# First attention of a fused block: row scores and transposed scores, compact projections, and a head pair as two 64-row tiles

## What was changed

Queries and keys are projected once, compact (16 rows a head), and split into a high and a low part (units C); a product with a 0/1 matrix (PICK) spreads them into the 64 rows of a head (units RK and RQ), with the mask row as before. Scores are made twice. By rows, for the maximum alone: the two heads of a pair are two products over 64 rows each, into two banks, and one VectorE instruction reduces both banks. The negated maxima are transposed (M) and sent by DMA into a further row of the queries (MAX_ROW), whose partner in the keys is one. Transposed, with keys on the partitions: one product of 512 columns gives both heads of a pair for 128 keys with the maximum already subtracted, the exponential writes it to SBUF, and it is the operand of the product by values as it stands. A column of ones in the values gives the sums; they are spread (B), inverted and multiplied in after the product. All is unrolled over 192 slots for 16 quads of heads, with batch b+1's projections as side units in the slots of batch b, in bank 7. The f32 pick matrices (1 MB) are a new load, and the weights of the first recurrent block load later.

```diff
+QUADS = B * H0 // 4
+T_END = 12 * QUADS
+S_AHEAD, AV_LAG = 20, 5
+FIRST_SLOT, LAST_SLOT = -40, T_END + 10
+def side_units():
+    out = []
+    for b in range(B):
+        at = 48 * (b - 1)
+        out += [(at + 9 + k, "C", b, k) for k in range(4)]
+        out += [(at + 21 + k, "V", b, k) for k in range(3)]
+        for g in range(HP0):
+            slot = at + 13 + 12 * (g // 2) + 4 * (g % 2)
+            out += [(slot, "RK", b, g), (slot + 2, "RQ", b, g)]
+    for q in range(QUADS):
+        out += [(12 * q - 6, "M", q, 0), (12 * q + 20, "B", q, 0)]
+    return sorted(out)
+SIDE = side_units()
+SIDE_AT = {x[0]: k for k, x in enumerate(SIDE)}
...
+            def max_rows(q):
+                sp.wait_ge(p_side_act, DONE[PLACE["M", q, 0]][1])
+                m = q % 4
+                for h in range(2):
+                    at = RS0 * h + MAX_ROW
+                    sp.dma_start(QS[at:at + 1, h, 2 * m:2 * m + 2, :].bitcast(F32), MT[q % 2][4 * h:4 * h + 4, :].bitcast(F32)).then_inc(ld_max, 16)
...
             def perceiver():
...
+                def side(k):
+                    _, kind, b, i = SIDE[k]
+                    before = k - (4 if k < N_EARLY else 1)
+                    if k == N_EARLY:
+                        before = max(j for j in range(k) if j % 4 == 3)
+                    if before >= 0:
+                        who, count = DONE[before]
+                        pe.wait_ge(side_done[who], count)
+                    bank = PS[:, 4 + k % 4 if k < N_EARLY else 7, :]
+                    if kind == "C":
+                        ct, late = i // 2, i % 2
+                        if i == 0:
                             pe.wait_ge(ld_kw, 16)
+                            pe.wait_ge(ld_h0, 32 * (b + 1))
+                        if i == 1:
+                            pe.wait_ge(ld_qw, 16)
+                        cols = slice(TC, KEYS0) if late else slice(0, TC)
+                        for c in range(CT):
+                            ins = mm(bank[:, 0:T if late else TC], KW[:, c, ct * P:(ct + 1) * P], HTOK[:, c, cols], start=c == 0, stop=c == CT - 1)
+                        if late:
+                            for c in range(CT):
+                                ins = mm(bank[:, T:2 * T], QW[:, c, ct * P:(ct + 1) * P], HTOK[:, c, cols], start=c == 0, stop=c == CT - 1)
+                    elif kind == "V":
+                        pe.wait_ge(ld_l0, 32)
+                        for kt in (2 * i, 2 * i + 1):
+                            for c in range(CT):
+                                ins = mm(bank[:, (kt % 2) * E:(kt % 2 + 1) * E], HTOK[:, c, kt * P:(kt + 1) * P], VW[:, c, :],
+                                         start=c == 0, stop=c == CT - 1)
+                    elif kind == "RK":
+                        ct, j = i // 4, i % 4
+                        pe.wait_ge(side_done["dve"], DONE[PLACE["C", b, 2 * ct + 1]][1])
+                        pe.wait_ge(p_pick, 1)
+                        pe.wait_ge(p_mask, 1)
+                        mm(bank, PICK_KH[:, j], KQ[0][:, ct, 0:TC], start=True, stop=False)
+                        mm(bank, PICK_KL[:, j], KQ[1][:, ct, 0:TC], start=False, stop=False)
+                        ins = mm(bank, MASK_ROWS_R, MASKB[:, b * TC:(b + 1) * TC], start=False, stop=True)
+                    elif kind == "RQ":
+                        ct, j = i // 4, i % 4
+                        for at, cols, high, low in ((0, slice(TC, KEYS0), PICK_KH, PICK_KL), (T, slice(KEYS0, KEYS0 + T), PICK_QH, PICK_QL)):
+                            mm(bank[:, at:at + T], high[:, j], KQ[0][:, ct, cols], start=True, stop=False)
+                            ins = mm(bank[:, at:at + T], low[:, j], KQ[1][:, ct, cols], start=False, stop=True)
+                    elif kind == "M":
+                        pe.wait_ge(ld_const, N_CONST)
+                        pe.wait_ge(p_mm, b + 1)
+                        ins = pe.transpose(bank[0:8, 0:P], MXC[b % 2], IDENT)
+                    else:
+                        pe.wait_ge(p_ave, b + 1)
+                        ins = mm(bank[:, 0:T], SUM0, AVE[b % 2], start=True, stop=True)
+                    ins.then_inc(p_side, 1)
+                def row_scores(n):
+                    b, g, u = n // 24, n % 24 // 3, n % 3
+                    if u == 0:
+                        if n == 0:
+                            pe.wait_ge(p_zero, 1)
+                        for kind in ("RK", "RQ"):
+                            who, count = DONE[PLACE[kind, b, g]]
+                            pe.wait_ge(side_done[who], count)
+                    if n >= 2:
+                        pe.wait_ge(p_mx, n - 1)
+                    for qt in (u,) if u < 2 else range(2):
+                        for h in range(2):
+                            rows = slice(h * RS0, (h + 1) * RS0)
+                            bank, keys = PS[:, 2 * (n % 2) + h, :], KS[rows, g, 0:TC]
+                            if u == 2:
+                                bank, keys = bank[:, qt * T:(qt + 1) * T], KS[rows, g, TC:KEYS0]
+                            ins = mm(bank, QS[rows, h, g, qt * P:(qt + 1) * P], keys, start=True, stop=True)
+                    ins.then_inc(p_s, 1)
+                def column_scores(t):
+                    q, kt, r = t // 12, t % 12 // 2, t % 2
+                    g = 2 * (q % 4) + r
+                    if t % 12 == 0:
+                        pe.wait_ge(ld_max, 32 * (q + 1))
+                    if t == 0:
+                        for who in ("act", "dve"):
+                            pe.wait_ge(side_done[who], max(c for w, c in DONE[:N_EARLY] if w == who))
+                    if t >= 2:
+                        pe.wait_ge(p_exp, t - 1)
+                    mm(PS[:, 4 + t % 2, :].rearrange("p (h n) -> p h n", h=2), KS[:, g, kt * P:(kt + 1) * P], QS[:, :, g, :],
+                       start=True, stop=True).then_inc(p_st, 1)
+                def by_values(c):
+                    q, kt = c // 6, c % 6
+                    b, m = q // 4, q % 4
+                    if kt == 0:
+                        if m == 0:
+                            pe.wait_ge(side_done["act"], DONE[PLACE["V", b, 2]][1])
+                        if q:
+                            pe.wait_ge(p_ave, q)
+                    pe.wait_ge(p_exp, 2 * c + 2)
+                    for j in range(4):
+                        head = 4 * m + j
+                        ins = mm(PS[R0 * j:R0 * j + R0, 6, 0:T], VB[b % 2][:, kt, head * R0:(head + 1) * R0],
+                                 PT0[c % 4][:, j // 2, (j % 2) * T:(j % 2 + 1) * T], start=kt == 0, stop=kt == KT0 - 1)
+                    ins.then_inc(p_av, 1)
+                for t in range(FIRST_SLOT, LAST_SLOT):
+                    if 0 <= t < T_END:
+                        column_scores(t)
+                    n, odd = divmod(t + S_AHEAD, 2)
+                    if not odd and 0 <= n < 24 * B:
+                        row_scores(n)
+                    c, odd = divmod(t - AV_LAG, 2)
+                    if not odd and 0 <= c < 6 * QUADS and c % KT0:
+                        for k in range(c - (c % KT0 == 1), c + 1):
+                            by_values(k)
+                    if t in SIDE_AT:
+                        side(SIDE_AT[t])
+                pe.wait_ge(ld_l0, 32)
+                pe.wait_ge(p_mx, 24 * B)
...
+                def low(k):
+                    _, _, b, i = SIDE[k]
+                    ct, late = i // 2, i % 2
+                    dve.wait_ge(p_high, 4 * b + i + 1)
+                    bank = PS[:, 4 + k % 4 if k < N_EARLY else 7, :]
+                    parts = ((TC, 0, T, "k_b"), (KEYS0, T, T, "q_b")) if late else ((0, 0, TC, "k_b"),)
+                    for to, at, n, bias in parts:
+                        ins = dve.scalar_tensor_tensor(KQ[1][:, ct, to:to + n], bank[:, at:at + n], cv(bias, ct),
+                                                       KQ[0][:, ct, to:to + n].bitcast(F32), ALU.add, ALU.subtract)
+                    ins.then_inc(p_side_dve, 1)
+                def latent_rows(k):
+                    g = SIDE[k][3]
+                    dve.wait_ge(p_side, k + 1)
+                    bank = PS[:, 4 + k % 4 if k < N_EARLY else 7, :]
+                    dve.tensor_scalar(KS[:, g, TC:KEYS0], bank[:, 0:T], cv("k_one"), None, ALU.add)
+                    for h in range(2):
+                        rows = slice(h * RS0, (h + 1) * RS0)
+                        ins = dve.tensor_scalar(QS[rows, h, g, :], bank[rows, T:2 * T], cv("q_one")[rows], None, ALU.add)
+                    ins.then_inc(p_side_dve, 1)
+                def row_max(n):
+                    b, g, u = n // 24, n % 24 // 3, n % 3
+                    q, r = 4 * b + g // 2, g % 2
+                    dve.wait_ge(p_s, n + 1)
+                    banks = PS[:, 2 * (n % 2):2 * (n % 2) + 2, :]
+                    out = MX[q % 2].rearrange("p k (h r t) -> p k h r t", h=2, r=2)
+                    if u < 2:
```

(164 more changed lines are left out.)

150 lines of the change are left out of this document (36 added, 114 removed).

## What the kernel has to compute

```python
# per batch b; q from x, keys and values from [context; x], 512 + 256 = 768 of them
q = x @ q_w + q_b                       # 16 heads x 16
k, v = split(concat(ctx, x) @ kv_w + kv_b)
scores = q @ k.T / 16                   # masked context keys: -1e30
p = softmax(scores, axis=-1)            # over 768 keys
x = x + (p @ v) @ out_w + out_b         # then rmsnorm and an MLP
```

## Where the time went without the edit

| what | value |
|---|---|
| time, median of 3 | 2188.52 us (2183.76 to 2189.13) |
| span of the profiled execution | 2177.4 us |
| first attention: first matmul to the issue of the next weights, behind the last product by values | 11.3 to 441.5 us |
| TensorE / VectorE / ScalarE / GpSimd busy over the span | 1937.1 / 1458.0 / 1019.3 / 633.3 us |

### Profiler output for the unedited kernel

The page is one execution under the profiler, slowest core; times in us unless marked ns, Lnnn a source line. Parts: engine busy times, 40 slices in busy tenths (PEclk is TensorE's granted clock), DMA queues, the critical chain, the costliest instruction groups (busy, mean ns, idle before and its releaser), DMA issues.

```text
span 2177.4 us, 35355 instructions
## 1 busy us (share of the span) xinstructions
PE 1937.1 (89%) x11576; PEld 1511.0 (69%) x11576; DVE 1458.0 (67%) x3322; ACT 1019.3 (47%) x2198; POOL 633.3 (29%) x1134
## 2 busy tenths in 40 slices
PE   7888888887977797778999999998799999999969
PEld 4656565655435433547888898887688988888856
DVE  4848484822596459655887788887477888877850
ACT  3747474731301320144555555555355555555531
POOL 2515151500042004211334334332143343343220
PEclk9999999999997899878999999999799999999989
DMA  4000000012001100110000000000000000000010
GB/s 186 9 15 0 14 0 0 0 39 96 0 0 39 39 0 1 39 60 16 13 21 19 7 19 19 12 10 13 17 21 8 20 19 12 19 19 7 3 39 20
DMA packets 17950, 48.65 MB, mean 22 GB/s; under 512 B 2132, under 2 KB 8407, under 8 KB 15959
## 3 DMA queue, kind: packets, MB, share of 16 engines
q1 hardware_dynamic: 17880, 47.74, 6.6%
HBM read 46.68 MB, written 1.05 MB: 22 GB/s over the span
## 4 chain that ended last, share of the span: by engine, by line
PE 49%; DVE 5%; issue 3%; ACT 2%; POOL 0%; DVEq 0%; ACTq 0%
PE psum L778 38%; PE psum L815 4%; PE psum L488 1%; PE psum L480 1%; ACT arena L1446 1%; DVE a_probs_low L1220 1%; DVE small L1169 1%; PE psum L467 1%; PE psum L596 0%; PE psum L879 0%; PE psum L735 0%; DVE x_by_token L1194 0%; DVE arena L951 0%; PE psum L902 0%; PE psum L605 0%
## 5 line engine op out<-in xcount | busy, mean ns | idle before, releaser
L1541 POOL TENSOR_TENSOR arena<-arena,small 128x32 f32<-128x32 f32 x256 | 61.8, 241 | 701.9 <-DVE small L1181 701.9
L1446 ACT ACTIVATE arena<-psum,small 128x512 f32<-128x512 f32 x256 | 175.8, 687 | 131.6 <-DVE small L1175 129.3
L778 PE MATMUL psum<-a_probs_high,a_values_high 128*128 128x256 f32 x512 | 147.1, 287 | 36.3 <-issue 21.6
L1220 DVE TENSOR_TENSOR a_probs_low<-psum,a_probs_high 128x512 fp32r<-128x512 f32 x256 | 176.1, 688 | 1.6 <-ACT a_probs_high L1470 1.6
L1169 DVE TENSOR_REDUCE small<-psum 128x1 f32<-128x512 f32 x256 | 174.2, 680 | 3.7 <-PE psum L778 3.7
L1542 POOL TENSOR_SCALAR arena<-arena,small 128x480 f32<-128x480 f32 x256 | 171.8, 671 | 0.0
L1437 ACT ACTIVATE a_keys_high<-psum,arena 128x512 fp32r<-128x512 f32 x128 | 88.3, 690 | 161.2 <-PE psum L778 161.2
L815 PE MATMUL psum<-selections,arena 128*128 128x128 f32 x1024 | 154.7, 274 | 0.0
L1638 POOL TENSOR_TENSOR arena<-arena 128x1024 f32<-128x1024 f32 x32 | 70.0, 2188 | 286.9 <-DVE arena L1095 286.9
L1470 ACT ACTIVATE a_probs_high<-psum 128x512 fp32r<-128x512 f32 x256 | 151.9, 593 | 3.0 <-PE psum L815 1.5
L1340 ACT ACTIVATE arena<-psum,small 128x768 f32<-128x768 f32 x128 | 115.6, 903 | 65.3 <-DVE small L1003 65.0
(11 more groups left out here) (225 smaller groups left out, 5351.0 us busy)
## 6 DMA issues: line engine op xcount, KB each, us to landing
arena<-in_wp SPq DMA_DIRECT2D x32, 257.0 KB, 2.6
arena<-in_w SPq DMA_DIRECT2D x4, 1024.0 KB, 6.3
ctx_by_channel<-in_wqt SPq DMA_DIRECT2D x2, 2048.0 KB, 11.2
ctx_by_channel<-in_wof SPq DMA_DIRECT2D x2, 2048.0 KB, 8.4
arena<-in_wo SPq DMA_DIRECT2D x32, 128.0 KB, 2.0
arena<-in_wv SPq DMA_DIRECT2D x16, 256.0 KB, 2.7
rwkv_weights<-in_rw SPq DMA_DIRECT2D x1, 3040.0 KB, 20.5
arena<-in_rw SPq DMA_DIRECT2D x1, 3040.0 KB, 9.9
```

Of the source, the lines that this page charges most:

```text
L778: ins = mm(out, x[u], y[v], start=k == 0 and j == 0, stop=k == len(lhsTs) - 1 and j == len(PARTS) - 1)
L1220: dve.tensor_tensor(PT3[n // 2 % 2][1][:, :, cols], PS[:, T_BANKS[n % 2], :].rearrange("p (k n) -> p k n", k=KT3), PT3[n // 2 % 2][0][:, : ...
L1446: A(P3[:, n % 4, :], PS[:, n % 2, :], ACT.Exp, bias=small(1, n, p), scale=SCALE3, accum_out=small(2, n, p)).then_inc(a_exp, 1)
```

## Forecast, written ahead of the run

It took TensorE to pace the first attention after the change: 17 to 19 us a quad, 272 to 304 us for 16, plus 11 us loads and 25 us stalls and drain, near 330 against 441; 2080 us, range 2035 to 2118.

## Timing with the edit

The edit saved 4.4% of the run time.

The kernel after takes 2088.14 us (median of 4, 2085.18 to 2093.34) against 2186.14 us for the kernel before (median of 4): a ratio of 0.9557 (95% interval 0.9529 to 0.9584), 98 us faster. The profiled execution has a span of 2084.1 us.

The account below looks back on a forecast made before the run.

Parts of the forecast that it names:

- The ring of scores, maximum and exponential: First attention before: tile by tile, a score tile waits for the exponential of two tiles earlier; the change breaks this.
- Step 1: First attention before: no engine full over 430 us (TensorE busy 359); a ring of waits holds tiles, the change breaks it.
- Step 2: First attention after the change: TensorE sets the pace, with VectorE and ScalarE under it.
- Step 3: TensorE's terms per quad of heads: 17 to 19 us, 272 to 304 for 16; with loads, stalls and drain near 330.
- The other side that it named: TensorE stream stalls on bank 7 and max rows' transfers, 9 us or more a quad; about 2210 us, slower chance 0.04.
- Step 4: Next batch's projections, spread over the slots, help break the ring; side work counted at 7 us a quad.
- Step 5: Row scores in the first attention: 2 us a quad if the two 64-row tiles run together, 4 us if not.
- Step 6: First attention after, per quad: VectorE about 13 us, ScalarE about 11.5 us, both under TensorE.

## Review

### Why the time came out as predicted, and where the reasons did not hold

**The main cause.** The ring of scores, maximum and exponential no longer holds TensorE up, and, to a smaller part, TensorE has less to do in the scores and values. Before, the tiles of a batch took 68.6 us, and TensorE was busy for 53.4 of them; most of the rest was scores that waited for the exponential of an earlier tile (50.4 us in the whole stage). After, the scores and values of a batch take 45.4 us, and TensorE is busy throughout: with the projections of three batches left out, a quad (four heads, 256 queries, eight tiles of before) took 11.35 us, at 45.00 busy of 45.00 us. So of the 93 us that the tiles of four batches gain, 61 us are waits that are gone and 32 us are work. The shorter list is a difference of two large terms: 48 transposes a quad go, 6.6 us at the pace of before (0.137 us each), and a second product of scores comes, 12 x 0.43 = 5.2 us. The row scores are 2.6 us a quad now, the values 3.4.

Two runs bear this out, each for a part. With the row maximum taken out of the old kernel's ring and TensorE's work left as it was, the waits for the exponential fell from 50.4 to 16.4 us and the kernel took 2148.8 us, 37 us less than before. With as many transposes put back as the change removed, into the new kernel without the later projections, a quad rose from 11.35 to 16.09 us and the profiled span by 76.9 us, so that after the change TensorE's work sets the pace. The rest of the split, the waits that the shorter ring kept and the 32 us of work, is read from the busy times of the two traces and is not shown by a run of its own.

**The sum of the measured gain.** Before, a batch took 107.7 us in the mean: 39.1 us of projections and 68.6 us of tiles. After, it takes 83.6 us: 45.4 us of scores and values, and 38.2 us that the projections add. So 23.2 us of a batch's 24.1 us come from the tiles and 0.9 us from the projections; four batches make 96 us, and the output projection starts 97 us earlier (345.2 against 442.2 us).

**Step 1: that no engine is full by itself before, that a ring of waits holds the tiles, and that the change breaks it.** Right in the main, and its worth was never put into the prediction. TensorE was busy 367 of the 431 us, and 61 of the 64 idle us lay in the tiles; all of these went. The prediction made its sum for the kernel after alone, so it could not say that about two thirds of the tiles' gain would be waits and one third a shorter list of work.

**Step 2: that TensorE sets the pace after.** Right for scores and values, as above. With the projections in the slots it is TensorE's work and its waits for bank 7, the one PSUM bank that the units in the slots share: 79 us of transposes added to the kernel after lengthened it by only 55 us (to 2142.7 us), since the waits for VectorE to empty that bank shrank.

**Step 3: the terms of the sum.** Scores, values and joins of a quad were put at 9.7 to 11.7 us; they measured 11.35. The transposed scores came out dearer (0.43 us to the next start, not 0.33), the row scores at 2.6 us of the 2 to 4. Projections were put at 7 us a quad plus 25 us for stalls and drain, 137 us in all; this is the term that was too small. They measured 38.2 us a batch, 153 us, about 33 us of it waits from 60 us on. With 9 us of loads, 182 us for 16 quads and 153 us, the sum is 344 us, and the stage ended at 345.2. The prediction's own terms add up to 308 to 340 us, and it took about 330; the stage came 97 us earlier and not 108, which is most of why the kernel took 2088 us and not 2080. The other side that it named, stalls of 9 us or more a quad at the units in the slots, did not come: those 33 us are 2 us a quad, and no wait for the transfer of the maxima shows.

**Step 4: that the projections of the next batch, spread over the slots, belong to what breaks the ring.** The sum counted them as TensorE's time, and that was right; a gain of their own they hardly have. Leaving the projections of three batches out took the kernel to 1975.9 us, 112 us less: spread out, they cost 37 us a batch of the whole time, nearly their 38.6 us from before. The shorter work of the compact form is paid back in waits: outside the scores and values (before, the stage less its tiles; after, less 16 quads of 11.35 us), TensorE was busy 154 us before and 116 us after, and stood idle 3 us before and 39 us after. The stream stops about 0.9 to 1.05 us at a compact projection and 0.8 us at the sums of a quad.

**Step 5: that the row scores take 2 us a quad if the two 64-row tiles run together, and 4 us if not.** They run together: two products of 512 columns take 0.50 us from start to end, as one does, and a quad's row scores 2.6 us. But the change of shape takes the gain away. With the row scores as products over all 128 rows, one behind the other, the kernel took 2080.9 us, 7 us less than with the tiles; a part of that goes with a higher clock near the start (0.94 against 0.66 from 30 to 60 us). The Trainium skill, in "TensorEngine Tiling (Array Packing)", under Tiling Modes, says that changing the tiling mode drains TensorE. The trace agrees: behind the same unit, the step from transposed scores to row scores takes 0.33 us when the shape changes and 0.23 us when it doesn't, and the pair of row scores itself is only 0.05 us shorter as tiles (0.42 against 0.47 us).

**Step 6: VectorE about 13 us a quad, ScalarE about 11.5, both under TensorE.** Right: 208 and 158 us in the 345 us, 13.0 and 9.9 us a quad, and both wait for TensorE's scores. That the time came within 8 us of the forecast rests on steps 2, 3 and 6, a sum for the kernel after; steps 4 and 5 gave reasons that the runs don't bear out, and step 1 a cause without a size.

### What to carry to other kernels

Take the pacing engine's time apart for both versions, not only for the new one. The time from one start to the same start a turn later, less the waits shown in between, is its work: here 7.90 us for four tiles was 6.45 us of work and 1.45 us of waits, and only so can one say which part of a gain is which. A busy share over a stage hides this: 367 of 431 us looked nearly full, and yet the waits gave about twice as much as the shorter list. Work that is spread into the slots of a full engine is not hidden; it costs what it costs, plus its waits for a bank that is emptied by others. A second bank for it was not tried. Splitting the array didn't pay here, where the neighbours in the stream have another shape; neighbours of the same shape were not tried.

### What the runs showed of the hardware that was not expected

- With less work for TensorE the kernel was slower, in the one run made. With four of six transposes of a tile left out of the kernel before, TensorE stood longer for the exponential (64.3 us against 50.4 from 11 to 441 us), the granted clock of the tiles fell from 0.97 to 0.77 and 0.82, in the next projections to 0.88, and the kernel took 2214.4 us, against 2186.1. That the lower clock came from the longer waits is an inference. The Trainium skill, in "TensorE: Matmul & The Clock Gate", Part 1, says that TensorE's clock is throttled by default, to 1.2 GHz, and that activity releases it to 2.4 GHz. The trace agrees with two levels: a matmul by values took 272 ns at its shortest and 421 ns in the median of the first batch's tiles (273 ns in the kernel before), and a mean of 0.77 is a mix of both.
- The kernel after has a stretch at the lower level of its own. Behind two waits of 0.72 and 2.07 us for the first maxima (up to 34.9 us) a product of 512 columns took 0.79 to 0.80 us in place of 0.50 until about 54 us, and the clock from 30 to 60 us was 0.66. With the row scores over all rows it was 0.94 there.
- The reciprocal of 128x256 from PSUM took VectorE 1749 ns, against 484 ns for an addition of the same size, and the next projection's first matmul waited up to 1.42 us for it.
- Four transposes of an identity in the stream of transposed scores cost 0.41 us, 0.10 us each, where those of the kernel before came 0.137 us apart (0.82 us for six). Why is open.
